# Quantised layer moved into the block of the normed and causal attention of an eight-layer decoder stack

## The diff under test

The quantised layer becomes generators like the others and moves into the block of the normed layer and the causal attention. Its weight tiles share memory with a work tile of the normed layer. Each engine takes three of its slots and then one of the four pieces of the normed layer's set-up, four times over; then its own slots up to its third stage; then one of its stages and two slots of the normed layer, seven times over. VectorE does the row statistics of the first batches behind the weights, where it did them ahead of the weights. Four pieces of the normed layer's set-up (the casts of the masks, the inverted mask row, the pick table and two clears) go from VectorE to GpSimd. The product back to the rows has one PSUM bank for all batches, where it had two in turn, and waits until VectorE has read the batch before. In the causal attention the rotations of queries and keys of batches 0 to 2 go from GpSimd to VectorE.

```diff
-def quantised_ffn_layer(K, W, loaded):
...
+PREP0 = 14
...
+def ternary_tiles(K, ctx, scratch):
...
+    return (sb("abs_sums", [P, 3]), sb("w_mean", [P, 3]), sb("w_inverse", [P, 3]), sb("w_down_mean", [P, 1]), scratch,
+            sb("w_ternary", [P, 3, F0], BF16))
...
+def quantised_ffn_programs(K, ctx, tiles, W, loaded, done):
...
+    ROWS, DOWN = OUT0 + 1, OUT0
...
+        def rows_out(b):
+            dve.wait_ge(s["down_ps"].sem, s["down_ps"].after(b))
+            dve.wait_ge(s["back"].sem, s["back"].after(b))
+            for t in range(T):
+                x = K.X[:, b * S + t * P:b * S + (t + 1) * P]
+                ins = nc.vector.scalar_tensor_tensor(x, K.PS[:, DOWN, t * D:(t + 1) * D], dd[:, b % 3, t:t + 1], x, ALU.mult, ALU.add)
+            ins.then_inc(s["done"].sem, 1)
+
+        for value, sem in loaded:
+            dve.wait_ge(sem, value)
+        for k, w in enumerate(weights):
+            nc.vector.tensor_reduce(wabs[:, k:k + 1], w[:], AX_X, ALU.add, apply_absolute_value=True).then_inc(K.sem("f0_abs_sums"), 1)
+            yield
+        yield
+        dve.wait_ge(K.sem("f0_sums_in_psum"), 1)
+        nc.vector.tensor_scalar(wmean[:], K.PS[:, MISC, 0:3], 1.0 / (F0 * D), 1e-5, ALU.mult, ALU.max).then_inc(w_step, 1)
+        dve.wait_ge(w_step, 1)
+        nc.vector.reciprocal(winv[:], wmean[:]).then_inc(w_step, 1)
+        nc.vector.tensor_scalar(wdown[:], wmean[:, 2:3], tg, None, ALU.mult).then_inc(w_step, 1)
+        yield
+        dve.wait_ge(w_step, 3)
+        for k, w in enumerate(weights):
+            nc.vector.tensor_scalar(wr[:, k], w[:], winv[:, k:k + 1], ROUND, ALU.mult, ALU.add).then_inc(w_step, 1)
+            yield
+        dve.wait_ge(w_step, 6)
+        for k in range(3):
+            nc.vector.tensor_scalar(wr[:, k], wr[:, k], ROUND + 1.0, ROUND - 1.0, ALU.min, ALU.max).then_inc(w_step, 1)
+            yield
+        dve.wait_ge(w_step, 9)
+        for k in range(3):
+            nc.vector.tensor_scalar(wq[:, k], wr[:, k], ROUND, None, ALU.subtract).then_inc(w_step, 1)
+            yield
+        row_stats(0)
+        row_stats(1)
+        yield
+        row_maximum(0)
+        row_maximum(1)
+        row_stats(2)
+        yield
+        yield
+        for b in range(B + 2):
+            if 1 <= b <= B:
+                round_hidden(b - 1)
+            if b < B:
+                hidden(b)
+            if b >= 2:
+                rows_out(b - 2)
+            if b + 3 < B:
+                row_stats(b + 3)
+            if b + 2 < B:
+                row_maximum(b + 2)
+            yield
+
+    def gpsimd(pool):
+        steps = Steps(K, "pool_step")
...
+        for _ in range(PREP0):
+            yield
+        scale_rows(0)
+        scale_rows(1)
+        yield
+        pool.wait_ge(w_step, 3)
+        round_rows(0)
+        round_rows(1)
+        yield
+        yield
+        for b in range(B):
+            if b + 2 < B:
+                scale_rows(b + 2)
+            scale_back(b)
+            if b + 2 < B:
+                round_rows(b + 2)
+            yield
+
...
+        def down(b):
+            pe.wait_ge(s["hqT"].sem, s["hqT"].after(b))
+            if b >= 1:
+                pe.wait_ge(s["done"].sem, s["done"].after(b - 1))
+            for t in range(T):
+                for c in range(F0C):
+                    mm = nc.tensor.matmul(K.PS[:, DOWN, t * D:(t + 1) * D], hqT[:, t, c], wq[:, 2, c * D:(c + 1) * D],
+                                          start=c == 0, stop=c == F0C - 1)
+            mm.then_inc(s["down_ps"].sem, 1)
...
+        for _ in range(3):
+            yield
+        pe.wait_ge(K.sem("f0_abs_sums"), 3)
+        nc.tensor.matmul(K.PS[:, MISC, 0:3], K.ones[:], wabs[:], start=True, stop=True).then_inc(K.sem("f0_sums_in_psum"), 1)
+        yield
+        pe.wait_ge(w_step, 1)
+        for _ in range(PREP0 - 4 + 2):
+            yield
+        turn_rows(0)
+        pe.wait_ge(w_step, 12)
+        up(0)
+        turn_rows(1)
+        yield
+        for b in range(B):
+            if b >= 1:
+                turn_hidden(b - 1)
...
+        turn_hidden(B - 1)
+        down(B - 1)
+        yield
...
@@ -1071,22 +1111,19 @@
         ins.then_inc(steps.sem, 1)
         dve.wait_ge(steps.sem, steps.next())
 
-    nc.vector.tensor_copy(K.pick_pairs[:], K.pick_f[:])
-    nc.vector.tensor_copy(K.keep_cols[:], K.mask_k1c[:]).then_inc(t["keeps"].sem, 1)
-    nc.vector.tensor_copy(K.hide_rows[0:C, :], K.mask_k1[0:C, :])
-    nc.vector.tensor_scalar(K.hide_rows[C:C + 1, :], K.mask_k1[C:C + 1, :], -1.0, 1.0, ALU.mult, ALU.add).then_inc(t["keeps"].sem, 1)
+    yield
     nc.vector.memset(t["nvblk"][:], 0.0)
-    nc.vector.memset(t["o"][:, :, I1:I1 + P], 0.0)
-    nc.vector.memset(t["mtok"][:], 0.0)
     step(nc.vector.tensor_tensor(t["nk"][:], W["x1_nk"][:], W["x1_nk"][:], ALU.mult))
     flat = t["nvblk"][:].rearrange("p c n -> p (c n)")
     nc.vector.tensor_copy(flat[0:DH1, 0:391:130], W["x1_nv_col"][0:DH1, :].broadcast_to([DH1, C1]))
     nc.vector.tensor_copy(flat[DH1:P, 1:392:130], W["x1_nv_col"][DH1:P, :].broadcast_to([DH1, C1])).then_inc(t["blocks"].sem, 1)
     step(nc.vector.tensor_reduce(t["nk_sq"][:], t["nk"][:], AX_X, ALU.add))
     nc.vector.tensor_scalar(t["nk_sq"][:], t["nk_sq"][:], 1e-24, None, ALU.max).then_inc(null_norm.sem, 1)
+    yield
     step(nc.vector.tensor_tensor(t["qk8"][:], W["x1_qs_col"][:], W["x1_ks_col"][:], ALU.mult))
     nc.vector.tensor_scalar(t["qk8"][:], t["qk8"][:], 8.0, None, ALU.mult).then_inc(t["gains"].sem, 1)
     nc.vector.tensor_scalar(t["gout"][:], W["x1_gout"][:], K.gates[:, 1:2], None, ALU.mult).then_inc(t["gains"].sem, 1)
+    yield
     dve.wait_ge(null_r.sem, null_r.after(0))
     step(nc.vector.tensor_scalar(t["nk"][:], W["x1_nk"][:], t["nk_r"][:, 0:1], -8.0, ALU.mult, ALU.mult))
     step(nc.vector.tensor_tensor(t["nk"][:], t["nk"][:], W["x1_qs"][:], ALU.mult))
@@ -1094,9 +1131,13 @@
     heads = t["sq"][:, 0].rearrange("p (h e) -> p h e", e=DH1)
     step(nc.vector.tensor_tensor(heads, W["x1_wq"][:].rearrange("p (h e) -> p h e", e=DH1), t["nk"][:].unsqueeze(1).broadcast_to([P, H1, DH1]), ALU.mult))
     nc.vector.tensor_reduce(t["wqn"][:], heads, AX_X, ALU.add).then_inc(t["gains"].sem, 1)
-
-
-def normed_attention_programs(K, ctx, W, loaded, work):
+    yield
+
+
+SETUP1 = 4
+
+
+def normed_attention_programs(K, ctx, W, loaded, work, rows_done):
 
     nc = K.nc
...
@@ -1154,6 +1195,7 @@
 
         def row_stats(b):
             u = b % 2
+            dve.wait_ge(rows_done.sem, rows_done.after(b))
             for t in range(T):
                 x = K.X[:, b * S + t * P:b * S + (t + 1) * P]
                 nc.vector.bn_stats(st[:, u, t, :], x).then_inc(steps.sem, 1)
@@ -1206,10 +1248,11 @@
             dve.wait_ge(steps.sem, reduced)
             nc.vector.reciprocal(orr[:, u], om[:]).then_inc(s["o_stats"].sem, 1)
 
-        row_stats(0)
         for value, sem in loaded:
             dve.wait_ge(sem, value)
-        x1_setup(K, W, t_, dve, steps, null_norm, null_r)
+        for _ in x1_setup(K, W, t_, dve, steps, null_norm, null_r):
+            yield
+        row_stats(0)
         for b, n in halves(3, 4):
             if alive(b):
                 dve.wait_ge(s["smax_ps"].sem, s["smax_ps"].after(b, n // 2 + 1))
@@ -1252,10 +1295,6 @@
         steps = Steps(K, "pool_step")
         for value, sem in loaded:
             pool.wait_ge(sem, value)
-        pool.wait_ge(null_norm.sem, null_norm.after(0))
-        nc.gpsimd.tensor_tensor(nk_r[:], nk_sq[:], K.neghalf[:, 0:1], ALU.pow).then_inc(null_r.sem, 1)
-        pool.wait_ge(keeps.sem, keeps.after(0))
-
         def masked_context(b):
             keys = slice(b * S, (b + 1) * S)
@@ -1326,9 +1365,24 @@
             x = K.X[:, b * S:(b + 1) * S]
             nc.gpsimd.tensor_tensor(x, x, y[:, u].rearrange("p t d -> p (t d)"), ALU.add).then_inc(s["done"].sem, 1)
 
-        row_scale(0)
+        nc.gpsimd.memset(t_["o"][:, :, I1:I1 + P], 0.0)
+        nc.gpsimd.memset(t_["mtok"][:], 0.0)
+        nc.gpsimd.tensor_copy(K.keep_cols[:], K.mask_k1c[:]).then_inc(keeps.sem, 1)
+        nc.gpsimd.tensor_copy(K.hide_rows[0:C, :], K.mask_k1[0:C, :]).then_inc(keeps.sem, 1)
+        pool.wait_ge(keeps.sem, keeps.after(0, 2))
+        nc.gpsimd.tensor_scalar(K.hide_rows[C:C + 1, :], K.mask_k1[C:C + 1, :], -1.0, 1.0, ALU.mult, ALU.add).then_inc(keeps.sem, 1)
+        yield
+        pool.wait_ge(keeps.sem, keeps.after(0, 3))
+        nc.gpsimd.tensor_copy(K.pick_pairs[:], K.pick_f[:]).then_inc(keeps.sem, 1)
+        yield
+        pool.wait_ge(null_norm.sem, null_norm.after(0))
+        nc.gpsimd.tensor_tensor(nk_r[:], nk_sq[:], K.neghalf[:, 0:1], ALU.pow).then_inc(null_r.sem, 1)
+        yield
+        pool.wait_ge(keeps.sem, keeps.after(0))
         for b in range(3):
             masked_context(b)
+        yield
+        row_scale(0)
         for b, n in halves(3, 4):
             if n == 0 and alive(b - 1):
@@ -1364,9 +1418,12 @@
             yield
 
     def scalar(act):
```

(110 more changed lines are left out.)

273 lines of the change are left out of this document (83 added, 190 removed).

## The program it belongs to

```python
    def _L0_ffn_ref(x, w_gate, w_up, w_down):
...
        def _weight_quant(w):
            scale = 1.0 / jnp.clip(jnp.mean(jnp.abs(w)), 1e-05)
            wq = jnp.clip(jnp.round(w * scale), -1.0, 1.0) / scale
            return w + jax.lax.stop_gradient(wq - w)

        def _act_quant(x):
            scale = 127.0 / jnp.clip(jnp.max(jnp.abs(x), axis=-1, keepdims=True), 1e-05)
            xq = jnp.clip(jnp.round(x * scale), -128.0, 127.0) / scale
            return x + jax.lax.stop_gradient(xq - x)

        def _bitlinear(x, w):
            return jnp.einsum('bsi,oi->bso', _act_quant(x), _weight_quant(w))
        gate = jax.nn.silu(_bitlinear(x, w_gate))
        up = _bitlinear(x, w_up)
        return _bitlinear(gate * up, w_down)

    def _L1_xattn_ref(x, context, mask, g_norm, Wq, Wkv, null_kv, q_scale, k_scale, Wo, g_out):
...
        def stable_layernorm(x, g):
            x = x / jax.lax.stop_gradient(jnp.max(x, axis=-1, keepdims=True))
            mean = jnp.mean(x, axis=-1, keepdims=True)
            var = jnp.var(x, axis=-1, keepdims=True)
            return (x - mean) * jax.lax.rsqrt(var + EPS) * g

        def l2norm(t):
            n = jnp.sqrt(jnp.sum(t * t, axis=-1, keepdims=True))
            return t / jnp.maximum(n, 1e-12)
        b, n, _ = x.shape
        x = stable_layernorm(x, g_norm)
        q = jnp.einsum('bnd,de->bne', x, Wq)
        kv = jnp.einsum('bmd,de->bme', context, Wkv)
        k, v = jnp.split(kv, 2, axis=-1)

        def split_heads(t):
            return t.reshape(t.shape[0], t.shape[1], HEADS, DIM_HEAD).transpose(0, 2, 1, 3)
        q, k, v = map(split_heads, (q, k, v))
        nk = jnp.broadcast_to(null_kv[0], (b, HEADS, 1, DIM_HEAD))
        nv = jnp.broadcast_to(null_kv[1], (b, HEADS, 1, DIM_HEAD))
        k = jnp.concatenate([nk, k], axis=2)
        v = jnp.concatenate([nv, v], axis=2)
        q = l2norm(q) * q_scale
        k = l2norm(k) * k_scale
        sim = jnp.einsum('bhid,bhjd->bhij', q, k) * SCALE
        max_neg = -jnp.finfo(sim.dtype).max
        m = jnp.pad(mask, ((0, 0), (1, 0)), constant_values=True)[:, None, None, :]
        sim = jnp.where(m, sim, max_neg)
        attn = jax.nn.softmax(sim.astype(jnp.float32), axis=-1).astype(sim.dtype)
        out = jnp.einsum('bhij,bhjd->bhid', attn, v)
        out = out.transpose(0, 2, 1, 3).reshape(b, n, INNER)
        out = jnp.einsum('bne,ed->bnd', out, Wo)
        return stable_layernorm(out, g_out)
    def _L1_ffn_ref(x, ...):
...
        def apply_rope(x):
            t, d = (x.shape[2], x.shape[3])
            half = d // 2
            pos = jnp.arange(t, dtype=x.dtype)[:, None]
            inv_freq = 1.0 / 10000.0 ** (jnp.arange(half, dtype=x.dtype) / half)
            ang = pos * inv_freq[None, :]
            sin, cos = (jnp.sin(ang), jnp.cos(ang))
            x1, x2 = (x[..., :half], x[..., half:])
            return jnp.concatenate([x1 * cos - x2 * sin, x1 * sin + x2 * cos], axis=-1)

        def mla_attention(x, Wq, Wdkv, Wuk, Wuv, Wo, ln_g, ln_b):
            b, t, _ = x.shape
            q = (x @ Wq.T).reshape(b, t, N_HEADS, HEAD_DIM).transpose(0, 2, 1, 3)
            latent = layernorm(x @ Wdkv.T, ln_g, ln_b)
            k = (latent @ Wuk.T).reshape(b, t, N_HEADS, HEAD_DIM).transpose(0, 2, 1, 3)
            v = (latent @ Wuv.T).reshape(b, t, N_HEADS, HEAD_DIM).transpose(0, 2, 1, 3)
            q = apply_rope(q)
            k = apply_rope(k)
...
    x = x + jnp.tanh(g_xattn[0]) * _L0_xattn_ref(_layernorm(x, axis=-1), ctx_768, mask_BxS_bk0, L0_xattn_Wq, L0_xattn_Wkv)
    x = x + jnp.tanh(g_ffn[0]) * _L0_ffn_ref(_layernorm(x, axis=-1), L0_ffn_w_gate, L0_ffn_w_up, L0_ffn_w_down)
    x = x + jnp.tanh(g_xattn[1]) * _L1_xattn_ref(_layernorm(x, axis=-1), ctx_768, mask_BxS2_bf1, L1_xattn_g_norm, L1_xattn_Wq, L1_xattn_Wkv, L1_xattn_null_kv, L1_xattn_q_scale, L1_xattn_k_scale, L1_xattn_Wo, L1_xattn_g_out)
    x = x + jnp.tanh(g_ffn[1]) * _L1_ffn_ref(_layernorm(x, axis=-1), L1_ffn_norm1_w, L1_ffn_norm2_w, L1_ffn_Wq, L1_ffn_Wdkv, L1_ffn_Wuk, L1_ffn_Wuv, L1_ffn_Wo, L1_ffn_ln_g, L1_ffn_ln_b, L1_ffn_gate_w, L1_ffn_gate_b, L1_ffn_W1, L1_ffn_b1, L1_ffn_W2, L1_ffn_b2)
...
```

## Where the time went without the edit

| what | value |
| --- | --- |
| time, median of 3 runs | 1406.95 us (1406.11 to 1414.71) |
| profiled execution, its own time | 1409.41 us |
| span of the profile | 1407.6 us, 26172 instructions |
| busy share: TensorE, VectorE, ScalarE, GpSimd | 88%, 59%, 45%, 41% |
| quantised layer, first VectorE statistic to last row update | 165.96 to 228.70 us |
| its stage on VectorE once filled, first hidden product to the next | 195.71 to 201.60 us, 5.89 us |
| set-up of the normed layer on VectorE | 229.88 to 237.8 us |
| first scores of the normed layer reduced | 266.16 us |
| GpSimd in the rotation of one tensor (product, two half products, sum) | 0.72, 0.40, 0.40, 0.73 us |

### Its profile

How to read it: one execution, slowest core, us unless ns; L and a number is a source line. 1 busy time by engine, 2 the same in 40 slices (tenths; PEclk the granted TensorE clock), 3 DMA queues, 4 the chain that set the end, 5 groups by cost and what they waited for, 6 DMA issues and landing times.

```text
span 1407.6 us, 26172 instructions
## 1 busy us (share of the span) xinstructions
PE 1233.6 (88%) x9536; PEld 859.7 (61%) x9547; DVE 823.7 (59%) x2600; ACT 639.9 (45%) x1310; POOL 575.4 (41%) x1098
## 2 busy tenths in 40 slices
PE   6898555799999979998999889989989899989897
PEld 3444222367778735554888644436877476878786
DVE  5788486465544268882566678844555443465654
ACT  1677453355454436664222257764223554332332
POOL 4343373766753486620443444432233782000000
PEclk9999865699999969998999869978999999999999
DMA  5000000000000040000000000003000000000001
GB/s 132 12 1 2 1 1 0 0 1 1 1 1 1 1 134 2 3 2 1 2 0 0 1 1 2 2 2 133 1 1 1 1 1 1 1 1 0 0 0 31
DMA packets 15335, 16.84 MB, mean 12 GB/s; under 512 B 6403, under 2 KB 12564, under 8 KB 14582
## 3 DMA queue, kind: packets, MB, share of 16 engines
q1 hardware_dynamic: 15222, 15.34, 3.6%
HBM read 14.28 MB, written 1.05 MB: 11 GB/s over the span
## 4 chain that ended last, share of the span: by engine, by line
PE 37%; DVE 6%; POOL 4%; issue 3%; ACT 2%; DVEq 0%; POOLq 0%; ACTq 0%
PE banks L3064 6%; PE banks L2446 4%; PE banks L3072 4%; PE banks L2194 3%; PE banks L2472 2%; PE banks L2810 2%; PE banks L2184 2%; PE banks L513 1%; PE banks L552 1%; PE banks L2781 1%; PE banks L2795 1%; PE banks L2857 1%; DVE x_resident L2137 1%; DVE f_hiddenT L3005 1%; DVE x_minus_max L527 1%
## 5 line engine op out<-in xcount | busy, mean ns | idle before, releaser
L527 DVE TENSOR_REDUCE x_minus_max<-banks 128x2 f32<-128x512 f32 x256 | 169.7, 686 | 54.0 <-PE banks L513 52.7
L535 ACT ACTIVATE x_probs<-banks 128x512 f32<-128x512 f32 x256 | 151.7, 601 | 88.9 <-PE banks L519 87.6
L513 PE MATMUL banks<-x_kT,x_qT 32*128 32x256 bf16 x512 | 103.7, 304 | 21.7 <-DVE x_minus_max L527 10.7
L3064 PE MATMUL banks<-xnT,w_f_w 128*128 128x256 f32 x512 | 119.8, 379 | 0.0
L519 PE MATMUL banks<-x_qT,x_kT 32*128 32x256 bf16 x512 | 99.1, 290 | 3.1 <-ACT x_probs L535 2.4
L3064 PEld LDWEIGHTS banks<-xnT,w_f_w 128*128 128x128 f32 x512 | 93.0, 190 | 10.3
L3039 ACT ACTIVATE f_gate<-banks 128x512 f32<-128x512 f32 x64 | 38.2, 597 | 127.6 <-PE banks L3064 127.6
L1797 DVE CUSTOM_DVE_ANT_0 x_work<-banks,hide_later_keys 128x128 f32<-128x128 f32 (+1 forms) x256 | 79.7, 352 | 24.3 <-PE banks L1910 22.8
L3005 DVE TENSOR_TENSOR f_hiddenT<-banks,f_gate 128x512 f32<-128x512 f32 x64 | 44.0, 688 | 70.9 <-ACT f_gate L3039 70.4
L3072 PE MATMUL banks<-w_f_w,f_hiddenT 128*128 128x128 f32 x512 | 69.6, 279 | 15.1 <-DVE f_hiddenT L3005 15.1
L513 PEld LDWEIGHTS banks<-x_kT,x_qT 32*128 32x128 bf16 x512 | 28.5, 95 | 86.7 <-DVE x_minus_max L527 52.4
(11 more groups left out here) (511 smaller groups left out, 3068.9 us busy)
## 6 DMA issues: line engine op xcount, KB each, us to landing
w_f_w<-in_f_w SPq DMA_DIRECT2D x5, 1024.0 KB, 7.0
out<-x_resident SPq DMA_DIRECT2D x1, 1024.0 KB, 5.1
x_resident<-in_x SPq DMA_DIRECT2D x1, 896.0 KB, 5.9
context_rows<-in_ctx SPq DMA_DIRECT2D x1, 768.0 KB, 4.9
contextT<-in_ctxT SPq DMA_DIRECT2D x1, 672.0 KB, 8.2
w_f_wg<-in_f_wg SPq DMA_DIRECT2D x1, 544.0 KB, 4.9
w_f_wu<-in_f_wu SPq DMA_DIRECT2D x1, 544.0 KB, 5.8
w_f_wd<-in_f_wd SPq DMA_DIRECT2D x1, 512.0 KB, 6.3
```

The lines of the kernel that those rows point to most:

```text
L513: mm = nc.tensor.matmul(K.PS[:, SMAX0 + m % 2, t * S:(t + 1) * S], h["qT"][r, c % 3, g, t * P:(t + 1) * P], h["kT"][r, c % 3, g, :], start ...
L527: K.nc.vector.tensor_reduce(h["nm"][:, b % 2, :, n], K.PS[:, SMAX0 + n % 2, :].rearrange("p (t n) -> p t n", t=T), AX_X, ALU.max, negate=T ...
L535: K.nc.scalar.activation(h["p"][:, n % (2 * HG)], K.PS[:, ST0 + n % 2, :], ACT.Exp).then_inc(s["p"].sem, 1)
L3064: mm = nc.tensor.matmul(K.PS[:, 2 * (e % 2) + k, c * S:(c + 1) * S], W[name][:, e * HE3 + c * P:e * HE3 + (c + 1) * P], K.norm["xnT"][:, u ...
```

## On the chip

The kernel now needs 0.95% more time.

The changed kernel takes 1423.67 us (median of four runs, 1417.89 to 1424.53), the kernel before 1406.62 us beside it (four runs, 1406.11 to 1414.71): a ratio of 1.0095, with a 95% interval of 1.0056 to 1.0135. In a later session the same two programs gave 1.0022 (0.9989 to 1.0055), with 1417.28 us for the changed one. It is a little slower; how much is uncertain between nothing and 1.3%. A few executions of either kernel, 1450 to 1457 us long, fell in a slower state and are left out of the ratios. The forecast was 1404 us.

A forecast was written before the change was run, and what follows sets the result against it. The prediction took the kernel around the change to be bound by chains of short waits, not one full engine. Its terms, +11 + 2 − 9.8 − 6, summed to −3 us, so 1404 us, range 1393 to 1415.

The forecast's parts named there:

- The term for the rotations: Causal attention's lead: first six rotations leave GpSimd's queue, three blocks at about 2 us each, −6 us.
- the start of the quantised layer: From VectorE's start on the layer to its first hidden product: some 23 to 24 us instead of 12.66, 11 us lost.
- The inversion of the key mask: Start of the quantised layer: 6.8 us on GpSimd, at its rate of 0.85 us for 256 elements; VectorE takes 1.22 us.
- The chain from statistics to product: Start of the quantised layer: statistics, row chain and first product cost about 11 us in series.
- the normed rows inside the stages: The normed layer's first statistics and rows inside the quantised layer's VectorE-bound stages add about 2 us.
- the hand-over: Last down product to the normed layer's first key sums: key projection follows at once, needs about 3.8 us, 9.8 us gained.
- its own wait of 4.4 us: GpSimd in the causal attention's lead: a latent scale with input ready at 495.3 us starts at 499.70 us.
- The strongest way to be slower: GpSimd's mask work over 10 us holds up null key and row chain, rotations only fill waits: 1415 us; over 1% slower 0.07.
- The other half of that case: Slower case, causal attention's lead: the rotations moved to VectorE only fill other waits; with the slow mask work, 1415 us.

## Review

### Why the prediction was wrong

The time was forecast as 1404 us and came out at 1423.67 us, and at 1417.28 us in a later session: no gain, and a small loss. Three of its terms held in size. The term for the rotations, −6 us, failed and came out between −0.2 and +1.3 us, which alone turns the forecast's −3 us into +3 to +4 us. A cost that it did not have, TensorE at half its clock for 20 us longer, added 4.8 us in the profiles.

**Held: the start of the quantised layer, +11 us.** With the row statistics behind the weights and the set-up of the normed layer, the first hidden product came 24.8 us after layer 0's last update, where it had come after 13.7 us: 11.1 us lost. One reason behind the number was wrong. The inversion of the key mask on GpSimd was put at 6.8 us from the rate of another operation; it took 1.90 us for its 2048 elements, and VectorE never waited for it. Instead some of VectorE's own operations took longer: the first of three alike in the rounding of the weights took 1.55 us and the others 0.48 us. That the sum came out is in part luck. The chain from statistics to product, put at 11 us, took 10.7 us. Moving the statistics ahead again brought only 2.3 us, as GpSimd's mask work then came behind the rows and VectorE waited 2.01 us for it.

**Held: the normed rows inside the stages, +2 us, and the hand-over, −9.8 us.** From the first product to the last down product the layer took 2.0 us more; no run shows that it is the normed layer's rows. From there to the normed layer's first key sums it took 2.9 us instead of 13.6: 10.7 us gained. All three together were forecast at +3.2 us and measured at +2.5 us. These moves are the body of the change, and they cancel: what is hidden at the hand-over is paid at the start. The change with the first rotations given back to GpSimd ran at a ratio of 1.0016 (0.9989 to 1.0044) to the kernel before.

**Failed: the rotations, −6 us.** They do leave GpSimd's queue, and GpSimd's expanded key of the causal attention's second batch comes 1.7 to 3.0 us earlier. But VectorE works in order too: it stood 5.66 us waiting for ScalarE in front of one rotation, while statistics of the normed layer, ready or not, were queued behind it. The third batch's key then came 2.3 us later than in the changed kernel with its rotations on GpSimd, and the eighth 1.3 us later; put into the kernel before by themselves, the rotations left the eighth within 0.2 us of where that kernel has it with as long a low clock and its rotations on GpSimd. So the term is −0.2 to +1.3 us by the traces. Timed, the rotations alone made the kernel before slower, by a ratio of 1.0042 (1.0022 to 1.0061), or 5.9 us, of which the traces put most to the clock (below). The step that failed was to price a shorter queue on one engine by its own wait of 4.4 us, without asking what the other engine's order would hold up. The wait did shrink, from 4.4 to 1.9 us. But one block later GpSimd waited 3.58 us for VectorE's statistics in four profiles with the rotations on VectorE (the whole change or the rotations alone), and 0.46 to 0.50 us in the five with the rotations on GpSimd; and it waited 4.42 us for ScalarE further on. Its queue had not been the last limit.

The Trainium skill, "GPSIMD Engine Reference", section "3.1 Elementwise — side-by-side cycle accounting", has an addition of two f32 tensors of 2048 elements 1.96 times as long on GpSimd as on VectorE. The trace has less, 0.42 us on VectorE for a rotation's full product of 256 elements and 0.72 us on GpSimd, 1.7 times. It points the same way; the faster engine was still no better place.

**Missing: TensorE's clock, about +5 us in the profiles.** No term spoke of it. In the lead of the causal attention (its first batches, which run beside the end of the normed layer) TensorE falls to 1.2 GHz after a nearly idle stretch, in all kernels. In both profiles of the kernel before it was back at 2.4 GHz after 27.3 us (3.4 us more at 1.2 GHz follow), in both of the changed kernel after 47.8 us, though in the first of these it was busy for 5.00 of 5 us in the windows from 535 us on. The price is read at the fourth batch, with the rotations on GpSimd: 81.2 to 81.3 us after the normed layer's last update with the long stretch, 76.5 us with the short one, so 4.8 us out of the profile's 8.5.

The long stretch is not the mark of one part of the change. The rotations alone, without the moved layer, had it, and so did the moved layer without the rotations. So did the kernel before with nothing but three memsets put in front of its quantised layer: there the lead ran as before up to the second batch's key and then lost the same 4.8 us. In that profile the memsets had delayed the stages by 5.2 us, and layer 0, which no edit touches, had ended another 4.7 us late by chance. The ratio of that kernel was 1.0032 (0.9997 to 1.0067), 4.5 us, which its own delay accounts for; so its times do not show the clock's cost.

How much of the clock is the change's and how much is chance was not separated. The kernel before was profiled twice, both times with layer 0 ending within 0.05 us of 164.9 us. The changed kernel's two profiles differ in stages of the same program: layer 0 ended at 164.3 and at 169.6 us, with TensorE at 2.4 GHz from 155 to 165 us in the first and at 1.2 GHz in the second; and a stretch at 1.2 GHz from about 235 us on lasted 34.1 and 47.8 us, with 110.6 and 113.1 us from the normed layer's first key sums to its first update.

The times go with the clock: over the 58 runs of the unchanged kernel under 1421.5 us, of 63, a mean granted clock lower by 0.01 goes with 8.6 us more, from 1404.83 us at 0.931 to 1421.03 us at 0.911 (the five others, 1421.9 to 1426.2 us, are not explained by the clock). The 13 runs of the changed kernel have medians of 1417.9 us and 0.916, the unchanged kernel's 1411.3 us and 0.922: 6.6 us apart, of which 0.006 of the clock would account for 5. This is a correlation; no run held the clock and changed nothing else.

The Trainium skill, "TensorE: Matmul & The Clock Gate", section "What's actually happening", says that the window behind the clock runs freely and is not reset when a kernel starts, so that the point at which the clock changes varies. The changed kernel's two profiles agree in layer 0, where TensorE had 2.4 GHz in one and 1.2 GHz in the other from 155 to 165 us. In the lead of the causal attention the two profiles of each kernel have the same length of stretch.

**The strongest way to be slower, GpSimd's mask work at over 10 us,** did not happen: cast and inversion took 3.8 us, and neither the null key nor the row chain waited for them. The other half of that case, rotations that only fill other waits, is what the traces show.

**What stays open.** How large the change's effect is: +0.95% in one session, +0.22% in the other. Why the low stretch is longer in every kernel but the one before, whether the kernel before also has it in some executions, and whether a shift of another size would shorten it. With the row statistics taken first, with the normed layer's last update where it was before (304.2 us after layer 0's), the changed kernel had the longest stretch of all, 51.2 us, so the time of arrival alone does not decide it. With products added in the lead it was 41.0 us, and the time no better. Why the normed layer's part, from its first key sums to its first update, took 1.6 us more is open too.

### What to carry to other kernels

When work is moved so that a hand-over is filled, write down what that work now stands in front of at its new place: here 11.1 us paid at the start ate the 10.7 us gained at the end. A queue relieved on one engine is a queue lengthened on another that also works in order, so price a move by the later of the two queues and by what would wait behind the new entry. And where a stage ahead holds TensorE near idle, read the granted clock in windows, and the clock of every run, before believing a sum of a few microseconds: here 20 us more at half the clock went with 4.8 us, more than the whole gain that was forecast.
